# A causal mask moved from TensorE's accumulation to an integer multiply on GpSimd, and one mean product moved behind the products with W_v

## Chip, cores and metric

The kernel runs as one program on the eight cores of one Trainium2 chip. Each core gets the 2,048 tokens of one of two batch items and hands back the 512 tokens that it owns. The metric is device time in microseconds of the slowest of the eight cores, as a median over runs; the profile shows one execution.

## What is computed

The reference, cut to its steps (the layer norm has no weights; `x` is 2 x 2048 x 256):

```python
x = x + attn_a(layernorm(x))   # linear attention, 16 heads of 64: q @ (k^T v) * scale @ W_o^T, no softmax
x = x + ffn(layernorm(x))      # x @ weight^T + pooled(x) @ disha
x = x + attn_b(layernorm(x))   # rope, 16 heads of 16, causal softmax attention, wo
x = x + ffn(layernorm(x))
# in attn_b:
scores = jnp.where(causal, scores, jnp.finfo(scores.dtype).min)
attn = jax.nn.softmax(scores, axis=-1)
```

## The kernel before

It is written engine by engine; every wait on a semaphore (`pe.wait_ge(p_ok, s + 1)`) stands in the code, and each engine runs its list in order.

**Front.** While x arrives tile by tile, PE forms the 256 x 256 Gram matrix of the normalised x (L1014) and turns the tiles (L851). Then come the weight products: Gram with W_v (`t1`, L1035), with W_k (`kvT`, L1048), W_o (`u_sb`, L1056), W_q (L1064), which give `m_sb`, the linear attention as one 256 x 256 matrix. The FFN's weights are `weff = weight^T + disha`; GpSimd adds the two (L364) once both have arrived. Their column mean is a product with a constant matrix (L1022), and DVE subtracts it (L752), so that the FFN can be applied to x that isn't normalised. Before, the mean product stands between the last Gram group and the last turn of tiles.

**Middle.** For four groups of 512 tokens: residual adds, norms, FFN, keys, queries and values, rope. Keys and queries are split in three bf16 parts (high, middle, low) and put in row stacks (`kst`, `qst`) by DMAs that SP issues. GpSimd, DVE and ACT share this work; GpSimd's last items are `rotated(3)` (L397), `rest(3)` (L401), `low(3)` (L407).

**Softmax attention.** Work is cut in eight blocks (`BLOCKS`: two halves of the core's own queries, 256 each, by four units of 4 heads), and each block in steps of one key tile of 128 keys: 8 steps in each block of the first half, 16 in each of the second, 96 in all (`STEPS`). For a step s:

- PE, `scores(s)` (L987): four matmuls, one a head, into two PSUM banks. On a *diagonal* step (`diagonal(s)`, 64 of the 96: all of the first half, every second one of the second half) part of the 128 keys lies after part of the queries, in a stripe of 32 query columns at `off = step_offset(s)`. There a second matmul of each head, identity times `mask_k` (L991), adds -1e30 to what is not to be seen.
- ACT (L591): one exponential over the four heads, PSUM to `prob` in SBUF, columns `off` to 256.
- PE, `weigh(s)` (L1004): four matmuls of values times `prob`, added up over the block.

PE works on pairs: scores(s), scores(s+1), some maxima, weigh(s-2), weigh(s-1), some more maxima. The maxima (L944 on PE, then L704 or L701 on DVE, 160 banks of them through a ring of three) find each query's largest score for later blocks; `maxima_plan` spreads them over the steps, and the last are done by step 71. At the end of a block's maxima DVE forms the negative maxima (`block_maxima`: L741, L743, L745), a row that SP copies into `qst` by DMA. After the last step DVE and PE bring the context through wo, the norm and the FFN.

## Time and profile before

| | |
|---|---|
| median of 3 runs | 277.24 us (276.88 to 277.36) |
| the profiled execution: its own time | 278.92 us |
| its span, slowest core (core 0) | 276.8 us |
| spans of the other seven cores | 272.3 to 274.8 us |
| PE busy | 241.8 us, 87% |
| DVE busy | 178.5 us, 64% |
| ACT busy | 133.0 us, 48% |
| GpSimd (POOL) busy | 47.6 us, 17%, 37 instructions |

The profile shows the slowest core unless a core is named. PE is TensorE's matmuls, PEld its weight loads; POOL is GpSimd. "L591" is line 591 of the kernel. Times in a timeline are from the span's start. A matmul's recorded length includes its way through the array, so matmuls that follow each other are compared by their starts.

### The profile page before, as it was taken

The page shows a single profiled execution, that of the slowest core. Times are in us where ns is not written, and L with a number is a line of the kernel's source. Part 1 is how long each engine was busy: PE and PEld are TensorE (multiplying, and loading weights), DVE is VectorE, ACT ScalarE, POOL GpSimd, SP SyncE. Part 2 cuts the span into 40 slices and gives each one's busy share as a digit, 9 for nine tenths or more (in the row PEclk, how much of TensorE's full clock was granted, in tenths as well). Part 3 has the DMA queues.
Part 4 walks back from the last instruction along what each step waited for, and adds up shares of the span by engine and source line. Part 5 has one row for each costly group of instructions (what it writes and reads, how often), then busy time and mean ns, then how long its engine had stood idle before and what let it go on. Part 6 is the DMA issues. An engine that isn't in the chain of part 4 may idle for free.

```text
span 276.8 us, 6744 instructions; the slowest of 8 cores (272.3 to 276.8 us)
## 1 busy us (share of the span) xinstructions
PE 241.8 (87%) x2673; PEld 165.3 (60%) x2673; DVE 178.5 (64%) x465; ACT 133.0 (48%) x218; POOL 47.6 (17%) x37
## 2 busy tenths in 40 slices
PE   0997999999999988698596989899999999899964
PEld 0895478788767664444243556566565666566643
DVE  3531131478817988868879699879889889133225
ACT  2781230031683465734417253566576675754640
POOL 4001000000014345749904203000000000000000
PEclk9998999999999999999959599999999999999989
DMA  5999940000000936602914560000000000000011
GB/s 158 281 282 285 307 172 2 18 1 0 4 0 0 207 80 166 119 0 59 210 22 109 130 149 4 4 3 2 3 3 2 3 4 2 3 0 4 2 38 38
DMA packets 21072, 19.88 MB, mean 72 GB/s; under 512 B 7986, under 2 KB 20018, under 8 KB 20914
## 3 DMA queue, kind: packets, MB, share of 16 engines
q1 hardware_dynamic: 21042, 19.46, 26.9%
q8 instruction: 22, 0.36, 0.6%
q14 instruction: 8, 0.07, 0.1%
HBM read 10.37 MB, written 0.52 MB: 39 GB/s over the span
## 4 chain that ended last, share of the span: by engine, by line
PE 56%; DVE 22%; DMA 7%; ACT 7%; issue 4%; SPq 3%; POOL 0%; DVEq 0%; ACTq 0%
PE ps L987 11%; PE ps L869 11%; PE ps L944 10%; PE ps L1004 7%; DVE pm L704 7%; DMA region_k<-in_disha 6%; DVE ps L701 3%; PE ps L851 3%; PE ps L1035 3%; PE ps L1064 3%; DVE nmb L745 2%; ACT region_p L591 2%; PE ps L923 2%; DVE region_p L677 2%; PE ps L917 1%
## 5 line engine op out<-in xcount | busy, mean ns | idle before, releaser
L591 ACT ACTIVATE region_p<-ps 128x1024 f32<-128x1024 f32 (+3 forms) x96 | 69.1, 772 | 57.0 <-PE ps L987 30.1
L704 DVE TENSOR_REDUCE pm<-ps 128x1 f32<-128x512 f32 x96 | 62.6, 686 | 12.4 <-PE ps L944 12.1
L944 PE MATMUL ps<-region_k,qst 96*32 96x512 bf16 (+3 forms) x640 | 48.6, 368 | 11.8 <-DVE pm L701 7.8
L987 PE MATMUL ps<-qst,region_k 98*128 98x256 bf16 (+7 forms) x384 | 45.3, 243 | 1.2 <-ACT region_p L591 1.1
L987 PEld LDWEIGHTS ps<-qst,region_k 98*128 98x128 bf16 x384 | 33.5, 99 | 12.3 <-ACT region_p L591 5.9
L1004 PE MATMUL ps<-region_p,vu 128*17 128x256 f32 (+7 forms) x768 | 40.0, 329 | 0.2 <-ACT region_p L591 0.2
L701 DVE CUSTOM_DVE_ANT_0 ps<-ps,masks 128x128 f32<-128x128 f32 (+1 forms) x64 | 31.1, 495 | 4.3 <-PE ps L944 3.9
L944 PEld LDWEIGHTS ps<-region_k,qst 96*32 96x32 bf16 x640 | 13.9, 96 | 28.7 <-DVE pm L701 14.4
L1004 PEld LDWEIGHTS ps<-region_p,vu 128*17 128x17 f32 x768 | 20.4, 100 | 17.2 <-issue 2.5
L991 PE MATMUL ps<-mask_k,ident_b 128*128 128x32 bf16 x256 | 28.1, 182 | 0.0
L991 PEld LDWEIGHTS ps<-mask_k,ident_b 128*128 128x128 bf16 x256 | 22.0, 97 | 0.4
L869 PE MATMUL ps<-wqkvo,region_t 128*128 128x256 f32 x80 | 20.3, 396 | 0.1
L1014 PE MATMUL ps<-region_k 128*128 128x256 f32 (+1 forms) x64 | 13.1, 366 | 7.5 <-ACT region_k L505 7.5
L378 POOL TENSOR_TENSOR region_p<-region_p,region_r 128x1024 f32<-128x1024 f32 x4 | 9.4, 2356 | 52.6 <-ACT region_p L473 52.6
L441 ACT ACTIVATE region_p<-ps 128x512 f32<-128x512 f32 x16 | 8.7, 586 | 19.2 <-PE ps L851 19.2
L869 PEld LDWEIGHTS ps<-wqkvo,region_t 128*128 128x128 f32 x80 | 15.0, 197 | 3.1 <-issue 1.0
L1014 PEld LDWEIGHTS ps<-region_k 128*128 128x128 f32 x64 | 11.5, 219 | 8.6 <-issue 7.4
L869 PE MATMUL ps<-m_sb,region_p 128*128 128x256 f32 x64 | 14.4, 380 | 0.6 <-DVE m_sb L772 0.6
L917 PE MATMUL ps<-region_t,wqkvo 128*128 128x512 f32 x32 | 14.8, 599 | 0.0
L869 PE MATMUL ps<-weff,region_p 128*128 128x256 f32 x64 | 14.5, 380 | 0.0
L869 PEld LDWEIGHTS ps<-m_sb,region_p 128*128 128x128 f32 x64 | 12.0, 190 | 2.5 <-ACT m_sb L530 1.0
L869 PEld LDWEIGHTS ps<-weff,region_p 128*128 128x128 f32 x64 | 11.9, 190 | 1.9 <-issue 0.4
(113 smaller groups left out, 296.9 us busy)
## 6 DMA issues: line engine op xcount, KB each, us to landing
region_k<-hml SPq DMA_DIRECT2D x24, 256.0 KB, 3.4
region_r<-in_rope SPq DMA_DIRECT2D x1, 2048.0 KB, 16.5
x<-in_x SPq DMA_DIRECT2D x3, 512.0 KB, 9.1
qst<-hml SPq DMA_DIRECT2D x24, 64.0 KB, 3.0
region_k<-in_wvT_a SPq DMA_DIRECT2D x1, 1024.0 KB, 14.7
region_k<-in_wkT_a SPq DMA_DIRECT2D x1, 1024.0 KB, 16.3
region_k<-in_woT_a SPq DMA_DIRECT2D x1, 1024.0 KB, 17.7
region_k<-in_wq_a SPq DMA_DIRECT2D x1, 1024.0 KB, 21.4
```

The costliest lines, as they stand in the source:

```text
L378: pool.tensor_tensor(kc[g % 2][:, :, 0:GTOK], kf[:, :, 0:GTOK], rope[:, 0:1, cols].to_broadcast([P, KC, GTOK]), ALU.mult).then_inc(cos_ok, 1)
L441: act.activation(to[:, :, half * 2 * P:(half + 1) * 2 * P], ps[:, TP + i % 2, :].rearrange("p (c t) -> p c t", c=KC), ACT.Copy).then_inc(t ...
L591: act.activation(prob[:, s % SLOTS_P, :, off:], ps[:, bank:bank + 2, :].rearrange("p b (h t) -> p (b h) t", t=QB)[:, :, off:], ACT.Exp, sc ...
L701: dve.tensor_tensor_reduce(bank[:, 0:keys], bank[:, 0:keys], mask_q[:, GTOK - keys:], 1.0, 3 * NEG, ALU.add, ALU.max, to).then_inc(mx_done, 1)
L704: dve.tensor_reduce(to, bank, AX.X, ALU.max).then_inc(mx_done, 1)
L869: last = pe.matmul(ps[:, bank, (j % 2) * D:(j % 2 + 1) * D], lhsT[:, c, j * P:(j + 1) * P], w[:, c, :], start=(c == chunks[0]), stop=(c == ...
L917: last = pe.matmul(ps[:, bank, :], wk[:, c, n * P:(n + 1) * P], xt[:, c, :], start=(c == 0), stop=(c == KC - 1))
L944: last = pe.matmul(ps[h * COLS:(h + 1) * COLS, bank, 0:keys], qst[0:KROWS, u * HG + h, (j * GT + a) * OT:(j * GT + a + 1) * OT], kst[0:KRO ...
L987: last = pe.matmul(to[:, off:], kst[:, u * HG + h, kb * P:(kb + 1) * P], qst[:, u * HG + h, half * QB + off:(half + 1) * QB], start=True, ...
L991: last = pe.matmul(to[:, off:off + OT], ident_b[:, :], mask_k[:, :], start=False, stop=True)
L1004: last = pe.matmul(ps[h * COLS:h * COLS + VW, OV, off:QB], vu[:, kb, u * HG + h, :], prob[:, s % SLOTS_P, h, off:], start=(kb == 0), stop= ...
L1014: last = pe.matmul(ps[:, KB + c, c * P:D], tile[:, c * P:(c + 1) * P], tile[:, c * P:D], start=(g == 0 and j == 0), stop=(g == GROUPS - 1 ...
```

## The change

On diagonal steps the mask matmul of each head is gone: `scores` is four matmuls on every step. Masking is now done behind the exponential. `seen` is a table of 0 and 1 (int32, 128 x 32), made once by DVE from the mask table. GpSimd multiplies the stripe of 32 columns of all four heads (128 x 4 x 32 elements of `prob`, read as int32) by it in place, once for each of the 64 diagonal steps (`hide_future`), after `p_ok` of the step, and `weigh(s)` of a diagonal step waits for `hid_ok` as well as for `p_ok`. As GpSimd runs in order, `rest(3)`, `low(3)` and the bias add on the core's own rows now stand at fixed places between these multiplies. The bf16 copy `mask_k` is gone.

Apart from that, the mean product of `weff` moves behind the products with W_v, into bank KB, and the wait on the centred weights moves from ahead of the W_k products to ahead of the W_q products.

```diff
-    mask_k = sb("mask_k", [P, OT], BF16)
+    seen = sb("seen", [P, OT], I32)
...
-        rest(3)
-        low(3)
-        pool.wait_ge(own_in, 16 * (GT + 1))
-        pool.tensor_tensor(xo, xo, wo_bias..., ALU.add).then_inc(own_bias, 1)
+        def hide_future(s):
+            pool.wait_ge(p_ok, s + 1)
+            off = step_offset(s)
+            tile = prob[:, s % SLOTS_P, :, off:off + OT].bitcast(I32)
+            pool.tensor_tensor(tile, tile, seen[:, :].unsqueeze(1).to_broadcast([P, HG, OT]), ALU.mult).then_inc(hid_ok, 1)
+
+        pool.wait_ge(seen_ok, 1)
+        for s in range(len(STEPS)):
+            if s == FIRST_STEP[UNITS]:
+                pool.wait_ge(own_in, 16 * (GT + 1))
+                pool.tensor_tensor(xo, xo, wo_bias..., ALU.add).then_inc(own_bias, 1)
+            if s == 7:
+                rest(3)
+            if s == 10:
+                low(3)
+            if diagonal(s):
+                hide_future(s)
...
-        dve.wait_ge(mean_ok, 1)                     # ahead of the copies of the Gram matrix
-        dve.tensor_tensor(weff, weff, ps[:, MB, 0:D]..., ALU.subtract).then_inc(weffc_ok, 1)
+        dve.wait_ge(mean_ok, 1)                     # behind the copies of t1
+        dve.tensor_tensor(weff, weff, ps[:, KB, 0:D]..., ALU.subtract).then_inc(weffc_ok, 1)
...
+        dve.tensor_scalar(seen[:, :], masks[:, GTOK:], 0.0, None, ALU.is_ge).then_inc(seen_ok, 1)
...
-                                 qst[...], start=True, stop=not diagonal(s))
-                if diagonal(s):
-                    last = pe.matmul(to[:, off:off + OT], ident_b[:, :], mask_k[:, :], start=False, stop=True)
+                                 qst[...], start=True, stop=True)
...
             pe.wait_ge(p_ok, s + 1)
+            if diagonal(s):
+                pe.wait_ge(hid_ok, HIDDEN[s])
...
-        pe.wait_ge(weff_ok, 1)                      # behind the last Gram group
-        pe.wait_ge(const_ok, 4)
-        for c in range(KC):
-            last = pe.matmul(ps[:, MB, 0:D], mean_w, weff[:, c, :], ...)
-        last.then_inc(mean_ok, 1)
         turn_first(GROUPS - 1)
...
+        pe.wait_ge(weff_ok, 1)                      # behind the products with W_v
+        pe.wait_ge(const_ok, 4)
+        for c in range(KC):
+            last = pe.matmul(ps[:, KB, 0:D], mean_w, weff[:, c, :], ...)
+        last.then_inc(mean_ok, 1)
         pe.wait_ge(wk_in, 16)
-        pe.wait_ge(weffc_ok, 1)
```

PE's queue in the front, before: behind the last Gram matmul (L1014) the mean product waits for `weff_ok`, and all that follows stands behind it.

```order
L1014 MATMUL ps<-region_k 128x128
L1022 MATMUL ps<-weff,region_t 128x256 [waits const_ok,weff_ok]
L1022 MATMUL ps<-weff,region_t 128x256
L851 MATMUL ps<-ident,region_k 128x128 [waits tr_sb]
L851 MATMUL ps<-ident,region_k 128x128 x3
...
L1027 MATMUL ps<-ident,region_k 128x128 [waits gram_sb]
L1035 MATMUL ps<-region_k 128x512 [waits tr_sb,wv_in]
...
L1048 MATMUL ps<-region_k 64x64 [waits t1_act,t1_dve,weffc_ok,wk_in]
```

The same place after the change (Gram is L1028 there, the turn L866, W_v L1044, the mean product L1050, W_k L1061):

```order
L1028 MATMUL ps<-region_k 128x128
L866 MATMUL ps<-ident,region_k 128x128 [waits tr_sb]
L866 MATMUL ps<-ident,region_k 128x128 x3
...
L1036 MATMUL ps<-ident,region_k 128x128 [waits gram_sb]
L1044 MATMUL ps<-region_k 128x512 [waits tr_sb,wv_in]
...
L1044 MATMUL ps<-region_k 128x512 x4
L1050 MATMUL ps<-weff,region_t 128x256 [waits const_ok,weff_ok]
...
L1061 MATMUL ps<-region_k 64x64 [waits t1_dve,t1_act,wk_in]
```

The mean product went from ahead of the turn to behind the eight matmuls with W_v, and the wait for the centred weights left the W_k row.

PE's queue in a pair of steps of the second half, before: a full step, then a diagonal one, whose four score matmuls alternate with four mask matmuls.

```order
L987 MATMUL ps<-qst,region_k 128x256 [waits p_ok]
L987 MATMUL ps<-qst,region_k 128x256 x3
L987 MATMUL ps<-qst,region_k 128x192 [waits p_ok]
L991 MATMUL ps<-mask_k,ident_b 128x32
L987 MATMUL ps<-qst,region_k 128x192
...
L1004 MATMUL ps<-region_p,vu 17x256 [waits p_ok]
L1004 MATMUL ps<-region_p,vu 17x256 x3
L1004 MATMUL ps<-region_p,vu 17x224 [waits p_ok]
L1004 MATMUL ps<-region_p,vu 17x224 x3
```

A pair after the change (scores are L1002 there, the maxima L959, the products with the values L1018):

```order
L1002 MATMUL ps<-qst,region_k 128x256 [waits p_ok]
L1002 MATMUL ps<-qst,region_k 128x256 x3
L1002 MATMUL ps<-qst,region_k 128x96 [waits p_ok]
L1002 MATMUL ps<-qst,region_k 128x96 x3
L959 MATMUL ps<-region_k,qst 32x512 [waits part_out1,part_out2,part_out0,mx_done]
...
L1018 MATMUL ps<-region_p,vu 17x256 [waits p_ok]
L1018 MATMUL ps<-region_p,vu 17x256 x3
L1018 MATMUL ps<-region_p,vu 17x128 [waits hid_ok,p_ok]
L1018 MATMUL ps<-region_p,vu 17x128 x3
```

The mask rows are gone, and the product with the values of the diagonal step has a second wait.

GpSimd's queue at its end, after the change; before, the rows without L429 (the multiply) stood there alone, one behind the other. L400 is `rotated(3)`, L404 `rest(3)`, L410 `low(3)`, L435 the bias add.

```order
L400 TENSOR_TENSOR region_p<-region_p 128x1280 [waits sin_ok,cos_ok]
L429 TENSOR_TENSOR region_p<-region_p,seen 128x4x32 [waits p_ok,seen_ok]
L429 TENSOR_TENSOR region_p<-region_p,seen 128x4x32 [waits p_ok] x6
L404 TENSOR_TENSOR region_p<-region_p,hml 128x1280 [waits hi_ok]
L429 TENSOR_TENSOR region_p<-region_p,seen 128x4x32 [waits p_ok] x3
L410 TENSOR_TENSOR hml<-region_p,hml 128x1280 [waits mid_ok]
L429 TENSOR_TENSOR region_p<-region_p,seen 128x4x32 [waits p_ok] x22
L435 TENSOR_TENSOR region_r<-region_r 128x1024 [waits own_in]
L429 TENSOR_TENSOR region_p<-region_p,seen 128x4x32 [waits p_ok] x32
```

The multiply of step 7 now stands behind `rest(3)`, and `low(3)` behind the multiplies of steps 7 to 9.

## Rows read from the trace of the kernel before

**Rows 1.** Spans of the cores: us from first to last instruction, mean clock.

```profile
core 0: 276.8 us, clock 0.963
...
core 7: 274.8 us, clock 0.969
```

**Rows 2.** Windows, core 0: busy us of each engine, PE clock, DMA share, GB/s.

```profile
162.70:174.90 12.20, 10.79 (x213) 6.80 (x211) 11.75 (x31) 5.17 (x10) 2.36 (x1) 1.00 0.16 35
174.90:186.30 11.40, 10.54 (x212) 6.78 (x209) 9.27 (x26) 7.15 (x12) 0.00 (x0) 1.00 0.02 4
...
197.56:217.41 19.85, 19.55 (x340) 12.04 (x341) 17.41 (x43) 12.80 (x17) 0.00 (x0) 1.00 0.01 2
```

**Rows 3.** Waits from 197.56 to 237.26, core 0: total us, times, longest.

```profile
DVE pm L704 <- PE ps L944: 4.6, 14, 0.5
...
PE ps L944 <- DVE pm L704: 0.3, 1, 0.3
```

**Rows 4.** Timeline of the front, core 0: start, us, engine, line, idle before.

```profile
23.43 1.26 POOL L364 TENSOR_TENSOR weff<-weff,region_k 128x512 f32<-128x512 f32 x1 [19.30 <-DMA region_k<-in_disha]
...
24.74 1.79 PE L1022 MATMUL ps<-weff,region_t 128*128 128x256 f32 x4 [2.01 <-POOL weff L364]
...
26.33 1.91 PE L851 MATMUL ps<-ident,region_k 128*128 128x128 f32 x8
...
29.02 7.11 PE L1035 MATMUL ps<-region_k 128*128 128x512 f32 x16 [0.56 <-ACT region_p L441]
```

**Rows 5.** One window of the front, core 0, columns as in Rows 2.

```profile
26.00:28.00 2.00, 2.00 (x10) 1.79 (x9) 1.22 (x3) 0.58 (x1) 0.00 (x0) 0.50 0.98 233
```

**Rows 6.** Timeline of the front, core 7, PE alone.

```profile
24.11 1.13 PE L1022 MATMUL ps<-weff,region_t 128*128 128x256 f32 x4 [0.43 <-POOL weff L364]
25.08 1.04 PE L851 MATMUL ps<-ident,region_k 128*128 128x128 f32 x8
...
26.95 7.11 PE L1035 MATMUL ps<-region_k 128*128 128x512 f32 x16
```

**Rows 7.** Timeline, core 0: the scores of steps 64 and 65.

```profile
223.57 0.72 PE L987 MATMUL ps<-qst,region_k 98*128 98x256 bf16 x5
...
224.16 0.27 PE L987 MATMUL ps<-qst,region_k 98*128 98x256 bf16 x1
...
224.27 0.18 PE L991 MATMUL ps<-mask_k,ident_b 128*128 128x32 bf16 x1
224.29 0.27 PE L987 MATMUL ps<-qst,region_k 98*128 98x256 bf16 x1
```

**Rows 8.** Timeline of GpSimd, core 0: a 256-element multiply.

```profile
126.72 0.73 POOL L381 TENSOR_TENSOR region_p<-region_p,region_r 128x256 f32<-128x256 f32 x1
```

**Rows 9.** Timeline, core 0: DVE's L745 beside two instructions of GpSimd.

```profile
135.56 2.88 POOL L397 TENSOR_TENSOR region_p<-region_p 128x1280 f32<-128x1280 f32 x1
...
135.66 2.80 DVE L745 TENSOR_TENSOR nmb<-nm,nmb 128x8 bf16<-128x8 f32 x1
...
147.49 2.61 POOL L401 TENSOR_TENSOR region_p<-region_p,hml 128x1280 f32<-128x1280 f32 x1 [9.05 <-ACT hml L489]
147.56 2.57 DVE L745 TENSOR_TENSOR nmb<-nm,nmb 128x8 bf16<-128x8 f32 x1
```

**Rows 10.** Timeline of PE, core 0: weigh(6) and weigh(7).

```profile
151.07 0.58 PE L1004 MATMUL ps<-region_p,vu 128*17 128x160 f32 x16
```

**Rows 11.** Timeline, core 0: steps 74 to 77, no maxima left.

```profile
237.31 1.41 ACT L591 ACTIVATE region_p<-ps 128x1024 f32<-128x1024 f32 x2 [0.67 <-PE ps L987]
...
237.47 0.84 PE L1004 MATMUL ps<-region_p,vu 128*17 128x256 f32 x16
...
239.03 1.30 ACT L591 ACTIVATE region_p<-ps 128x1024 f32<-128x1024 f32 x2 [0.32 <-PE ps L987]
```

**Rows 12.** Timeline, core 0: the last two exponentials and products.

```profile
263.35 1.19 ACT L591 ACTIVATE region_p<-ps 128x1024 f32<-128x1024 f32 x2 [0.43 <-PE ps L987]
...
264.43 0.69 PE L1004 MATMUL ps<-region_p,vu 128*17 128x256 f32 x16 [0.25 <-ACT region_p L591]
```

More of the change, by code:

```diff
@@ L16 @@
 BF16 = mybir.dt.bfloat16
+I32 = mybir.dt.int32
 ACT = mybir.ActivationFunctionType
@@ L94, in diagonal @@
     return kb >= JA * BLOCKS[n][0]
+HIDDEN = [sum(diagonal(r) for r in range(s + 1)) for s in range(len(STEPS))]
 def tiles_of(u, j):
@@ L255, in core_program @@
     wv_in, wk_in, wo_in, wq_in = (sem(n) for n in ("wv_in", "wk_in", "wo_in", "wq_in"))
-    ffn_in, layer_in, rope_in, ones_in, own_in, mask_ok = (
-        sem(n) for n in ("ffn_in", "layer_in", "rope_in", "ones_in", "own_in", "mask_ok"))
+    ffn_in, layer_in, rope_in, ones_in, own_in, seen_ok = (
+        sem(n) for n in ("ffn_in", "layer_in", "rope_in", "ones_in", "own_in", "seen_ok"))
     const_ok, ident_ok, weff_ok, mean_ok, weffc_ok = (sem(n) for n in ("const_ok", "ident_ok", "weff_ok", "mean_ok", "weffc_ok"))
@@ L271, in core_program @@
     mx_ok, mx_done, nm_ok, m_in = (sem(n) for n in ("mx_ok", "mx_done", "nm_ok", "m_in"))
-    sc_ok, p_ok, pv_ok, o_done, rec_ok = (sem(n) for n in ("sc_ok", "p_ok", "pv_ok", "o_done", "rec_ok"))
+    sc_ok, p_ok, hid_ok, pv_ok, o_done, rec_ok = (sem(n) for n in ("sc_ok", "p_ok", "hid_ok", "pv_ok", "o_done", "rec_ok"))
     own_bias, c_tr, c_sb, wo_ok, x3_ok, ff_ok, y_ok, stored = (
@@ L364, in _ @@
         pool.tensor_tensor(weff[:, :, :], weff[:, :, :], dsh, ALU.add).then_inc(weff_ok, 1)
-        pool.wait_ge(layer_in, LAYER)
-        pool.tensor_copy(mask_k[:, :], masks[:, GTOK:]).then_inc(mask_ok, 1)
         pool.wait_ge(rope_in, 16)
@@ L987, in scores @@
                 last = pe.matmul(to[:, off:], kst[:, u * HG + h, kb * P:(kb + 1) * P],
-                                 qst[:, u * HG + h, half * QB + off:(half + 1) * QB], start=True, stop=not diagonal(s))
-                if diagonal(s):
-                    last = pe.matmul(to[:, off:off + OT], ident_b[:, :], mask_k[:, :], start=False, stop=True)
+                                 qst[:, u * HG + h, half * QB + off:(half + 1) * QB], start=True, stop=True)
             last.then_inc(sc_ok, 1)
@@ L1018, in _ @@
                 turn_first(g)
-        pe.wait_ge(weff_ok, 1)
-        pe.wait_ge(const_ok, 4)
-        for c in range(KC):
-            last = pe.matmul(ps[:, MB, 0:D], mean_w, weff[:, c, :], start=(c == 0), stop=(c == KC - 1))
-        last.then_inc(mean_ok, 1)
         turn_first(GROUPS - 1)
@@ L1037, in _ @@
             last.then_inc(t1_ok, 1)
+        pe.wait_ge(weff_ok, 1)
+        pe.wait_ge(const_ok, 4)
+        for c in range(KC):
+            last = pe.matmul(ps[:, KB, 0:D], mean_w, weff[:, c, :], start=(c == 0), stop=(c == KC - 1))
+        last.then_inc(mean_ok, 1)
         pe.wait_ge(wk_in, 16)
-        pe.wait_ge(weffc_ok, 1)
         for n in range(2):
@@ L1059, in _ @@
         pe.wait_ge(wq_in, 16)
+        pe.wait_ge(weffc_ok, 1)
         for r in range(PAIRS):
@@ L1106, in _ @@
         pe.wait_ge(ones_in, 16)
-        pe.wait_ge(mask_ok, 1)
         for s, (n, kb) in enumerate(STEPS):
```

6 lines of the change are left out of this document (3 added, 3 removed).

## The prediction

> **What bounds the kernel now.** I read the cores' spans first, then windows of the attention, then who waits for whom, then the timeline at the places that the change touches. Core 0 is the slowest of the profiled execution, 2.0 us behind core 7, the next [rows 1]. The execution took 278.92 us at a span of 276.8 us, so 2.1 us lie around the span. The median of the runs shown is 277.24 us: less 2.1, that is a span of 275.1 us, about what core 7 has. So I take it that core 0's extra delay belongs to the profiled execution and mostly not to the timed runs.
>
> From 162.7 to 174.9 us (steps 16 to 23) DVE is busy 11.75 of 12.20 us: DVE bounds there. From 174.9 to 186.3 us PE has 10.54 and DVE 9.27 of 11.40 us. In the second half of the queries one block of sixteen steps takes 19.85 us, with PE busy 19.55 and DVE 17.41 [rows 2]. In two such blocks DVE waits 4.6 us for PE's maxima, and PE only 0.3 us for DVE [rows 3]. The reader should see the bound pass from DVE to PE at about step 24. From step 72 on no maxima are left, and PE and ACT alternate: an exponential pair starts every 1.72 us (237.31, 239.03), made of the full exponential, then the next scores [rows 11].
>
> **The front, core 0.** GpSimd's sum of the FFN weights ends at 24.69 us, because disha landed late, and PE has stood still for 2.01 us for it, from 22.73 us; mean product, turn and flip follow, and the W_v products start at 29.02 us [rows 4]. The granted clock in that stretch is 0.50, the 1.2 GHz level, behind that idle time [rows 5]; the mean product has 1.79 us of PE there against 0.97 us from start to start on core 7 (24.11 to 25.08) at the upper level [rows 6]. After the change the turn starts at 22.73 us. On core 7 the turn starts at 25.08 and the W_v products at 26.95, 1.87 us later [rows 6]; so here they start at 24.6 instead of 29.0 us, 4.4 us earlier, and the mean product is paid back behind them at 0.97 us. Net 3.5 us for core 0. On core 7 the wait was 0.43 us: Gram ends at 23.68, W_v starts at 25.55 instead of 26.95, 1.4 us earlier, less 0.97: 0.4 us [rows 6]. The centring on DVE is needed ahead of the W_q products alone, with the W_k and W_o products between, so it costs nothing; without that cover it would cost its 0.69 us. The slowest core thus has 276.8 - 3.5 = 273.3 us against 274.8 - 0.4 = 274.4 us: the end is set by the others, at about 274.5 us.
>
> **The masks on PE.** 64 diagonal steps with four mask matmuls each, 256 in all, are removed. In step 65 score and mask together take 0.13 us from start to start (224.16 to 224.29). Five full scores and the first pair's wait lie between 223.57 and 224.16, so five scores take at most 0.59 us, 0.12 each; with the mask between the last two taken out it is about 0.11 [rows 7]. A mask so costs 0.02 to 0.03 us; I take 0.027, 6.9 us of PE for all. How much reaches the end, by steps:
> - 0 to 15, 64 masks, 1.7 us: six steps lie ahead of the long stalls of DVE, which set the time [rows 9]; of the rest I take 0.7.
> - 16 to 23, 32 masks, 0.9 us: DVE bounds, 0.2 us.
> - 24 to 31, 32 masks, 0.9 us: 0.6.
> - 32 to 71, 80 masks, 2.2 us: PE bounds and DVE has 4.6 us of waits in two blocks to give; 1.9.
> - 72 to 79 and 88 to 95, 32 masks, 0.9 us: the alternation with ACT runs over the full scores, the masks are in the short ones; 0.
> - 80 to 87, 16 masks, 0.4 us: 0.3.
>
> Sum 3.7 us. Bounds: all of it, 6.9, and with DVE taking the place of PE everywhere, 1.0.
>
> **The multiply on GpSimd.** 128 elements a partition. GpSimd's two-input instructions take 0.73 us for 256 elements [rows 8], 1.26 for 512 [rows 4] and 2.88 for 1,280 [rows 9]: 2.1 ns an element above some 0.18 us, so 0.45 us for 128. No row shows an int32 multiply. From below, half of the 256-element row is 0.36 us; from above, one slowed as much as the whole of that row is long would be 1.2 us (0.45 + 0.73). I take 0.45, since element count is all that the nearest rows differ in, plus 0.1 us for the two semaphores. That is 0.55 us between the exponential and weigh(s). In PE's order a whole scores(s+1) and weigh of the step before lie between. The margin is smallest in the alternation: the exponential pair begun at 237.31 ends at 238.72, weigh(74) and weigh(75) come one period of 1.72 us behind the group begun at 237.47, at 239.2, and the second of them half a group of 0.84 us later, at about 239.6 [rows 11]. The result is there at 239.3: 0.3 us of cover. Elsewhere in the second half the cover is over 1 us. Only at the very end is it bare: the last exponential ends at 264.54, the last product would start with the 264.43 group's second part [rows 12] at about 264.9 and now starts at 265.1; with its wait, +0.3 us.
>
> **What is moved on GpSimd.** `rest(3)` stood at 147.49 to 150.10 us and now holds back the multiply of step 7 to 150.6; PE's weigh(6) and weigh(7) ran at 151.07 anyway, because PE waited for DVE [rows 9, 10]. `low(3)` goes behind the multiplies of steps 7 to 9, which lie in the time in which ACT forms the middle part and GpSimd waits for it. Its parts go to SP's queue at the same time as before, so SP's DMAs shift by 0.1 us at most. The bias add falls between the multiplies of steps 31 and 33, with two exponentials between. Cost 0.
>
> **DVE beside GpSimd.** DVE's L745, 128 x 8 elements, took 2.80 us beside GpSimd's L397 and 2.57 us beside L401, and ended with them [rows 9]. So DVE instructions with two SBUF operands wait out what GpSimd has running. The two long ones stay, as the same instructions meet. Five later blocks' L743 and L745 can each meet a multiply of 0.45 us: at most 4.5 us, at even odds of some 0.2 a piece and where DVE does not bound, 0.2 us. "GPSIMD Engine Reference" of the Trainium skill, in its key points, says that GpSimd shares SBUF interfaces with VectorE and contends with its two-port modes and its instructions with two SBUF inputs. By that rule the 64 multiplies are a danger to DVE, and the rows of L745 agree with it; the maxima read PSUM and go free. If each of the ten met one in full the sum would be 4.3 us worse.
>
> **Sum.** Slowest span 274.5 - 3.7 + 0.3 + 0.2 = 271.3 us, with 2.1 around it 273.4 us for an execution like the profiled one (278.92 before). Against the median, where core 0's delay is not there: 277.24 - 0.4 (core 7's front) - 3.2 = 273.6. I forecast 273.5 us.
>
> **Rivals.**
> - DVE takes PE's place in the whole attention: 1.0 us of the masks stays, 0.5 is given back, 0.4 from the front: 276.3 us. For it: 11.75 of 12.20 us, and 17.41 of 19.85 [rows 2]. Against it: the 4.6 us of waits [rows 3].
> - The multiply is slow, over its cover. Point of decision: from 0.45 + 0.3 = 0.75 us on, each of the eight pairs of steps 72 to 79 and 88 to 95 is late by the excess. At 1.2 us, the upper bound, 8 x 0.45 = 3.6 us and 0.75 at the end: 277.9 us, slower. At 1.5 us it is 280.6. "GPSIMD Engine Reference", § Performance versus the Vector engine, states about 2.6 cycles an element for two inputs, and its table of engine selection tells to leave such work to VectorE. By it 128 elements are 0.28 us by an estimate, beside dispatch, so it speaks against the engine but not for this rival's price.
> - More than the sum: a long stall of L745 falls out (it starts only 0.07 us behind L401 [rows 9]; then the multiply of step 7 holds PE, which leaves some 0.7 us), or timed runs have core 0's delay too (2 us): 271.5 us.
> - Nothing moves: the gains are DVE's waits, and the end stays: 277.1 us.
>
> **How the numbers follow.** Forecast 0.60, DVE as bound 0.13, slow multiply 0.12, more 0.10, nothing 0.05. The range reaches from the second gain, 271.3, to DVE's case, 276.5; beyond it are the slow multiply and the nothing case, 0.17, and little at the low end. The measurement tells about 0.2% (0.55 us) from no change. Faster by more: 0.60 + 0.10 + most of 0.13 = 0.81; same 0.08; slower 0.11.
>
> **What would show it.** A front without PE's wait for L364's sum, W_v at about 24.6 us on a core with a late disha and clock 1.00. A multiply of 0.45 us. Blocks of 19.85 us at 18.9 to 19.1 us, DVE's waits for PE in two of them down to about 3 us. An exponential pair still every 1.72 us in steps 72 to 79. It is wrong if PE waits on GpSimd ahead of the products with the values, if DVE instructions other than L743 and L745 grow, or if the multiply takes over 0.75 us.

## The result, and the profile after

The changed kernel takes 274.47 us (median), the kernel before 277.3 us on the same chip: ratio 0.9887, 95% interval 0.9846 to 0.9929. The profiled execution took 273.4 us, against 278.92 before. Some executions of both kernels had one die at a lower clock throughout and are left out; where too few are left for a ratio, kernels are compared by the mean span of the undisturbed cores, with its standard error of 0.1 to 0.5 us.

The cores' spans (columns as in [rows 1]):

```profile
core 0: 271.6 us, clock 0.962
core 1: 271.1 us, clock 0.969
...
core 6: 268.6 us, clock 0.968
core 7: 270.9 us, clock 0.962
```

All cores are shorter, core 0 by 5.2 us and core 7 by 3.9 us. The multiply, as the page groups it (busy us, mean ns of one, idle time ahead):

```profile
L429 POOL TENSOR_TENSOR region_p<-region_p,seen 128x128 int32<-128x128 int32 x64 | 28.6, 456 | 87.1 <-ACT region_p L606 87.1
L1018 PE MATMUL ps<-region_p,vu 128*17 128x256 f32 (+7 forms) x768 | 40.7, 332 | 0.5 <-ACT region_p L606 0.4 <-POOL region_p L429 0.2
```

One multiply takes 0.456 us, and PE of core 0 waited for a multiply 0.2 us in the whole kernel, all of it at the last product. On the other seven cores it is 0.9 us, for a reason that comes below. GpSimd itself waits: 87.1 us for exponentials.

The front of core 0, where [rows 4] stood before:

```profile
23.23 1.04 PE L866 MATMUL ps<-ident,region_k 128*128 128x128 f32 x8
25.09 7.11 PE L1044 MATMUL ps<-region_k 128*128 128x512 f32 x16 [0.66 <-ACT region_p L456]
32.03 1.03 PE L1050 MATMUL ps<-weff,region_t 128*128 128x256 f32 x4
32.99 2.08 PE L1061 MATMUL ps<-region_k 128*64 128x64 f32 x64
```

The products with W_v start 1.86 us behind the turn, and the mean product takes 0.96 us from start to start behind them.

A block of sixteen steps and the stretch in which PE bounds (columns as in [rows 2]), and who waits for whom from 191 to 230 us (as in [rows 3]), core 0:

```profile
192.00:211.20 19.20, 18.91 (x315) 11.00 (x311) 17.44 (x43) 12.85 (x18) 3.66 (x8) 1.00 0.01 3
```

```profile
DVE pm L719 <- PE ps L959: 2.4, 8, 0.4
```

The block is 0.65 us shorter (19.85 before). PE has 0.64 us less in it, DVE the same 17.4. DVE's waits for PE fell from 4.6 us in two blocks to 2.4 us in these 39 us; PE still bounds.

The alternation behind the last maxima, answering to [rows 11]:

```profile
231.87 1.41 ACT L606 ACTIVATE region_p<-ps 128x1024 f32<-128x1024 f32 x2 [0.68 <-PE ps L1002]
...
233.59 1.30 ACT L606 ACTIVATE region_p<-ps 128x1024 f32<-128x1024 f32 x2 [0.32 <-PE ps L1002]
```

An exponential pair starts every 1.72 us, as before. The end, answering to [rows 12]:

```profile
257.82 1.19 ACT L606 ACTIVATE region_p<-ps 128x1024 f32<-128x1024 f32 x2 [0.43 <-PE ps L1002]
...
258.89 0.63 PE L1018 MATMUL ps<-region_p,vu 128*17 128x256 f32 x8 [0.35 <-ACT region_p L606]
...
259.09 0.46 POOL L429 TENSOR_TENSOR region_p<-region_p,seen 128x128 int32<-128x128 int32 x1 [1.17 <-ACT region_p L606]
...
259.69 0.25 PE L1018 MATMUL ps<-region_p,vu 128*17 128x32 f32 x8 [0.17 <-POOL region_p L429]
```

The product with the last values waits for the multiply; DVE's copy behind it starts 2.18 us after the last exponential pair, before 1.87 us: 0.31 us at the end.

**Two things that the forecast didn't have** show when the attention is cut at the start of the last instruction (L745 before, L760 now) of each block's negative maxima. The stretches are named by the steps at which these maxima are due; times in us, one core of each sort:

```
                       2-8    8-16  16-24  24-40  40-56  56-72  to the end
before, core 7         11.7    15.8  12.4   20.6   19.9   19.8   40.9
after, core 7          11.8    13.6  12.0   21.6   19.1   19.2   40.9
after, core 3          11.5    14.8  12.1   19.9   19.1   19.2   40.9
```

First, the stretch from step 8 to 16 takes 13.6 us on cores 1, 2, 5 and 7 and 14.8 or 14.9 us on the others, where 15.8 to 16.1 us were usual before. Two things have changed there. The second long stall of L745 [rows 9] is gone on seven cores: their L760 takes 0.17 us, and `rest(3)` starts 0.04 or 0.05 us behind it. Only on core 0 is `rest(3)` first, at 143.73, and L760 takes 2.50 us. In the stall's place PE waits 0.76 us for the multiply of step 7, which stands behind `rest(3)`. Core 7:

```profile
144.60 0.17 DVE L760 TENSOR_TENSOR nmb<-nm,nmb 128x8 bf16<-128x8 f32 x1
144.65 2.61 POOL L404 TENSOR_TENSOR region_p<-region_p,hml 128x1280 f32<-128x1280 f32 x1 [0.70 <-ACT hml L504]
...
147.82 0.25 PE L1018 MATMUL ps<-region_p,vu 128*17 128x32 f32 x8 [0.76 <-POOL region_p L429]
```

The stall does not tell 13.6 from 14.8 us, as cores 3, 4 and 6 have neither the stall nor the shorter stretch. What differs is how long the granted clock is 0.50 behind this place (core 7, then core 3):

```profile
150.00:152.00 2.00, 2.00 (x24) 0.72 (x20) 1.70 (x6) 0.82 (x2) 2.00 (x3) 0.50 0.51 130
152.00:154.00 2.00, 2.00 (x38) 1.18 (x26) 1.67 (x6) 0.35 (x1) 0.09 (x1) 0.91 0.26 55
```

```profile
152.00:154.00 2.00, 2.00 (x22) 1.23 (x15) 1.28 (x4) 0.00 (x0) 0.00 (x0) 0.50 0.48 119
154.00:156.00 2.00, 2.00 (x39) 1.17 (x38) 1.37 (x5) 1.08 (x2) 0.76 (x2) 0.74 0.84 219
```

With the stall (core 0) or without it (3, 4 and 6) the stretch takes 14.8 or 14.9 us when the clock stays low that long, and 1.3 us less on the four cores on which it rises earlier.

Second, the stretch from step 24 to 40 takes 19.9 us on three cores (3, 4 and 6) and 21.5 to 21.7 us on five; before it took 20.6 us. DVE, GpSimd and PE of core 0 at its start, and windows of 2 us:

```profile
170.73 0.94 POOL L429 TENSOR_TENSOR region_p<-region_p,seen 128x128 int32<-128x128 int32 x2 [1.32 <-ACT region_p L606]
...
170.81 0.41 DVE L760 TENSOR_TENSOR nmb<-nm,nmb 128x8 bf16<-128x8 f32 x1
```

```profile
171.36 0.22 PE L965 MATMUL ps<-ident_b,nmb 128*16 128x128 bf16 x1 [0.66 <-DVE nmb L760]
171.87 0.24 PE L959 MATMUL ps<-region_k,qst 96*32 96x128 bf16 x4 [0.29 <-DVE pm L719]
172.46 0.40 PE L959 MATMUL ps<-region_k,qst 96*32 96x512 bf16 x4 [0.36 <-DVE pm L719]
```

```profile
170.00:172.00 2.00, 1.05 (x29) 0.58 (x21) 1.90 (x7) 1.42 (x3) 0.91 (x2) 1.00 0.06 12
172.00:174.00 2.00, 1.64 (x28) 1.03 (x28) 1.49 (x5) 0.61 (x1) 0.00 (x0) 0.90 0.00 1
174.00:176.00 2.00, 2.00 (x25) 0.83 (x18) 1.16 (x4) 0.69 (x2) 0.87 (x2) 0.50 0.02 2
```

L760 waits out a multiply (0.41 us instead of 0.17), PE's row transpose waits 0.66 us for it, two shorter waits follow, and then the granted clock is 0.50, the 1.2 GHz level. On core 3 the same three waits of PE stand in its trace, 0.66, 0.29 and 0.36 us, and the clock stays at 1.00:

```profile
174.00:176.00 2.00, 2.00 (x42) 1.36 (x38) 1.79 (x6) 1.12 (x3) 0.87 (x2) 1.00 0.02 2
```

The difference, 21.5 or 21.6 against 19.9, is 1.6 to 1.7 us. The experiments are about these two places, and about what each part gave.

### The profile page after: what moved, and what is told of

Its sections match the earlier page's. It is cut to its first block, busy times and chain, and to the rows that moved or that the text cites. A ratio compares the mean times of both kernels' runs of the same rounds, so it can differ in the third digit from the quotient of the medians.

```text
span 271.6 us, 6355 instructions; the slowest of 8 cores (268.6 to 271.6 us)
## 1 busy us (share of the span) xinstructions
PE 236.4 (87%) x2417; PEld 158.1 (58%) x2417; DVE 178.8 (66%) x466; ACT 133.0 (49%) x218; POOL 75.9 (28%) x100
## 4 chain that ended last, share of the span: by engine, by line
PE 58%; DVE 19%; ACT 8%; issue 5%; POOL 4%; DMA 3%; SPq 1%; POOLq 0%; DVEq 0%; ACTq 0%
PE ps L884 11%; PE ps L1002 10%; PE ps L959 9%; PE ps L1018 7%; DVE pm L719 7%; PE ps L1028 5%; PE ps L866 4%; PE ps L1044 3%; PE ps L1078 3%; DVE ps L716 2%; DMA qst<-hml 2%; ACT region_p L606 2%; PE ps L938 2%; DVE region_p L692 2%; ACT hml L504 1%
## 5 line engine op out<-in xcount | busy, mean ns | idle before, releaser
L959 PE MATMUL ps<-region_k,qst 96*32 96x512 bf16 (+3 forms) x640 | 49.1, 368 | 12.7 <-DMA qst<-hml 5.8
L429 POOL TENSOR_TENSOR region_p<-region_p,seen 128x128 int32<-128x128 int32 x64 | 28.6, 456 | 87.1 <-ACT region_p L606 87.1
L1002 PE MATMUL ps<-qst,region_k 98*128 98x256 bf16 (+7 forms) x384 | 40.1, 248 | 1.9 <-ACT region_p L606 1.7
L1018 PE MATMUL ps<-region_p,vu 128*17 128x256 f32 (+7 forms) x768 | 40.7, 332 | 0.5 <-ACT region_p L606 0.4
L1002 PEld LDWEIGHTS ps<-qst,region_k 98*128 98x128 bf16 x384 | 30.3, 100 | 13.4 <-ACT region_p L606 6.1
L959 PEld LDWEIGHTS ps<-region_k,qst 96*32 96x32 bf16 x640 | 14.6, 96 | 31.9 <-DVE pm L716 16.5
L1018 PEld LDWEIGHTS ps<-region_p,vu 128*17 128x17 f32 x768 | 20.7, 100 | 16.8 <-issue 3.2
L1028 PE MATMUL ps<-region_k 128*128 128x256 f32 (+1 forms) x64 | 13.8, 379 | 7.1 <-ACT region_k L520 7.1
L1028 PEld LDWEIGHTS ps<-region_k 128*128 128x128 f32 x64 | 12.0, 226 | 8.4 <-issue 7.0
L456 ACT ACTIVATE region_p<-ps 128x512 f32<-128x512 f32 x16 | 8.6, 587 | 15.0 <-PE ps L866 14.9
L884 PE MATMUL ps<-m_sb,region_p 128*128 128x256 f32 x64 | 14.4, 380 | 0.6 <-DVE m_sb L786 0.6
L932 PE MATMUL ps<-region_t,wqkvo 128*128 128x512 f32 x32 | 14.8, 599 | 0.0
L410 POOL TENSOR_TENSOR hml<-region_p,hml 128x1280 bf16<-128x1280 f32 x4 | 10.5, 2614 | 7.4 <-ACT hml L511 7.2
## 6 DMA issues: line engine op xcount, KB each, us to landing
region_r<-in_rope SPq DMA_DIRECT2D x1, 2048.0 KB, 15.4
region_k<-in_wkT_a SPq DMA_DIRECT2D x1, 1024.0 KB, 15.4
region_k<-in_woT_a SPq DMA_DIRECT2D x1, 1024.0 KB, 15.8
```

What stands on the lines that cost most here:

```text
L410: pool.tensor_tensor(hml[:, 2, :, :], kc[g % 2], hml[:, 1, :, :], ALU.subtract).then_inc(low_ok, 1)
L429: pool.tensor_tensor(tile, tile, seen[:, :].unsqueeze(1).to_broadcast([P, HG, OT]), ALU.mult).then_inc(hid_ok, 1)
L884: last = pe.matmul(ps[:, bank, (j % 2) * D:(j % 2 + 1) * D], lhsT[:, c, j * P:(j + 1) * P], w[:, c, :], start=(c == chunks[0]), stop=(c == ...
L932: last = pe.matmul(ps[:, bank, :], wk[:, c, n * P:(n + 1) * P], xt[:, c, :], start=(c == 0), stop=(c == KC - 1))
L959: last = pe.matmul(ps[h * COLS:(h + 1) * COLS, bank, 0:keys], qst[0:KROWS, u * HG + h, (j * GT + a) * OT:(j * GT + a + 1) * OT], kst[0:KRO ...
L1002: last = pe.matmul(to[:, off:], kst[:, u * HG + h, kb * P:(kb + 1) * P], qst[:, u * HG + h, half * QB + off:(half + 1) * QB], start=True, ...
```

## Experiments

Each chip's runs of the kernel before have a mean span of 273.85 to 274.19 us, so differences of mean spans are given against those of the same chip. "Changed kernel" is the kernel behind the diff.

**1. The front alone.** The kernel before with the front's part of the diff:

```diff
-        pe.wait_ge(weff_ok, 1)          # behind the last Gram group
-        for c in range(KC): last = pe.matmul(ps[:, MB, 0:D], mean_w, ...)
...
+        for c in range(KC): last = pe.matmul(ps[:, KB, 0:D], mean_w, ...)   # behind the products with W_v
```

> The kernel before with the mean product behind the products with W_v, masks as before. Theory: a typical core gains 0.4 us there and a core whose disha lands late 3.5 us, so the median falls by 0.4 to 1 us, to 276.3 to 276.9 us; the W_v products start 1.85 us behind the last turn on every core, at clock 1.00. Rival: the front carries most of the change's 3 us, and the median falls by 2 us or more, since timed runs have late cores too.

Ratio 0.9962 (0.9946 to 0.9978), mean span 273.17 us, 0.9 under the kernel before. The stretches of the attention from step 16 on are those of before (12.4, 20.6, 19.9 us), and in the profiled execution PE waits for the sum of the FFN weights on no core. The gain is near the upper end of the expectation, far from the rival's 2 us.

**2. The masks alone.** The changed kernel with the front of before (the inverse of that diff).

> The change without its front: masks by GpSimd's multiply, mean product where it was. Theory: 2.0 to 2.8 us faster than before, at 274.5 to 275.3 us, and a 16-step block of the second half takes 19.15 us instead of 19.85. Rival (the front carries the gain): within 1 us of before. In both the stretch from step 24 to step 40 shows whether the halved clock that five of eight cores of the changed kernel have there comes with the masks' change (20.6 us before; 21.5 with it, 19.9 without) or from the front's new times.

Mean span 272.55 us, 1.5 under before; there is no ratio for this kernel, and the expected 2.0 to 2.8 us were not reached. The stretches are those of the changed kernel: 13.6 or 14.4 to 14.8 from step 8 to 16 on five of six undisturbed cores, 19.9 (cores 0, 2, 5) or 21.5 and 21.6 us (1, 3, 4) from 24 to 40, then 19.1. Both surprises thus come with the masks' part of the change, not with the front.

**3. Multiply as in the change, and matmuls of zeros at the masks' places on PE.** The output is unchanged, as the zeros add nothing.

```diff
-                                 qst[...], start=True, stop=True)
+                                 qst[...], start=True, stop=not diagonal(s))
+                if diagonal(s):
+                    last = pe.matmul(to[:, off:off + OT], ident_b[:, :], zeros_k[:, :], start=False, stop=True)
```

> The changed kernel with 256 mask matmuls put back on PE that add a table of zeros, the masking itself still by the multiply. Theory: PE's time is what the masks cost, so this loses all of that gain: 0.7 us in each block of the second half (19.85 again), 2.5 to 4 us in all, 277 to 278.5 us. Rival: PE's saved time is not what is gained; then it stays within 1 us of 274.5. For the clock: if fewer matmuls let it fall at steps 24 to 28, no core shows the halved clock there (20.6 us from step 24 to 40 on all eight); if DVE's L760, which now waits out a multiply (0.41 us instead of 0.17), is the cause, the cores still show 21.5.

Ratio 0.995 (0.991 to 0.9989), mean span 273.68 us, 0.4 under before: the gain is all but gone, as the theory had it. It holds the front's gain and the multiply's cost; against the front alone it is 0.5 us longer, with a standard error of 0.2. The stretches are 16.0, 12.4, 20.6, 19.8 us on core 0, as before. The DVE instruction at step 24 takes 0.17 us on every core, so it meets no multiply, and the clock stays at 1.00 there on the four undisturbed cores: with PE's work back both surprises are gone, although all 64 multiplies run.

**4. No masking multiply.** It leaves out the masking, so future keys count in the diagonal stripes.

```diff
-            if diagonal(s):
-                hide_future(s)
...
-            if diagonal(s):
-                pe.wait_ge(hid_ok, HIDDEN[s])
```

> The changed kernel without the 64 multiplies and without the wait on them: keys after a query are not masked out in the softmax, so its output differs. Theory: the multiply is covered but for the end: 0.3 to 0.5 us faster than the changed kernel, the last product 0.3 us earlier. Rival: the multiplies hold DVE or PE at many places and cost 1 us or more. For the clock at steps 24 to 28: L760 takes 0.17 us again; if its hold was the cause, no core falls to half there; if the missing mask matmuls are, five or so of eight still do.

Ratio 0.9858 (0.9805 to 0.9911), mean span 269.57 us, 4.5 under before. From step 24 to 40 it takes 19.7 us on every undisturbed core: L758 (L760 of the changed kernel) takes 0.17 us at step 24, PE's transpose waits 0.42 us instead of 0.66, and the clock stays at 1.00. Against experiment 5 that is 1.5 us by the differences to before, where 0.3 to 0.5 us were expected: the rival, 1 us or more, is right. In the profiled executions it is 1.6 us faster than experiment 5 from step 24 to 40, 1.7 us faster from step 72 to the end (39.3 against 41.0 us on average) and 1.0 us slower from step 2 to 24. So little of the multiply's price is PE waiting for it; most lies in two stretches in which the clock falls with it on most cores and seldom or never without it. For the second, at the end, no run shows why.

**5. The changed kernel again**, on the chip of the three runs that follow.

> The changed kernel itself, for the spans of its undisturbed cores on the chip of this batch. By both theories 1.0 to 1.3% faster than before, 274 to 275 us when before is 277 to 278; the cores that show the halved clock between step 24 and step 40 take 21.5 us there, the others 19.9.

Times 274.70, 275.57 and 277.86 us; mean span 270.88 us, 3.0 under before. Seven of eight cores have 21.5 or 21.6 us from step 24 to 40, one 19.9; six have 13.6 from 8 to 16. The parts, 0.9 us for the front and 1.5 us for the masks, sum to 2.4 us against 3.0 here on another chip; the standard error of that difference is 0.5 us.

**6. PE's row transpose last in its step**, so that DVE's L760 has more time.

```diff
-        at[MAXIMA_END[n] + 1].insert(0, ("rows", n))
+        at[MAXIMA_END[n] + 1].append(("rows", n))
```

> The changed kernel with PE's transpose of each block's row of maxima (and DVE's copy of it) at the end of its step's maxima instead of at their head, so that PE has maxima to do while DVE's L760 waits out a multiply. Theory (PE's idle stretch behind L760's wait lets the clock fall at step 24): no core shows the halved clock there, 19.9 us on all, mean span of undisturbed cores 0.8 to 1.2 us lower than the changed kernel's. Rival (the clock falls there for want of the mask matmuls, whatever waits): the dip stays on half of the cores and the mean span within 0.3 us.

The theory is right on the place: 19.8 us on seven cores, 21.3 on one. L760 still takes 0.40 us, but PE's wait at that place is 0.20 us. It is wrong on the total: times of 274.21 and 274.77 us, mean span 271.12 us against 270.88. From step 16 to 24 it takes 12.4 us instead of 12.0, and 13.0 to 15.4 on the cores (1, 4, 5, 6) that had 13.5 to 14.3 from step 8 to 16.

**7. The multiply of step 7 ahead of `rest(3)`**, so that neither DVE's L760 nor PE's product of step 7 has to wait for it.

```diff
-            if s == 7:
-                rest(3)
             if diagonal(s):
                 hide_future(s)
+            if s == 7:
+                rest(3)
```

> The changed kernel with the multiply of step 7 ahead of rest(3) on GpSimd. Theory: rest(3) starts 0.7 us later, DVE's L760 of step 8 is through before it on all eight cores (0.17 us instead of up to 2.5), and weigh(7) isn't held: from the third to the fourth block's maxima 12.0 to 13.6 us on all cores instead of 13.6 to 14.9, 1 to 2 us off the mean span. Rival: the parts of the last token group come 0.7 us later and the maxima that need them wait, so that nothing is gained.

Both waits are out on all cores: L760 takes 0.17 us, PE no longer waits for that multiply, and the clock stays at 1.00, with 11.8 to 12.0 us from step 8 to 16. The next stretch takes 14.0 to 15.7 us instead of 12.0, and the mean span is 271.56 us, no gain, as the rival had it. What ends PE's idle time there is a transfer (timeline of core 0: start, us, idle time ahead):

```profile
155.40 0.83 PE L959 MATMUL ps<-region_k,qst 96*32 96x512 bf16 x12
158.88 0.62 PE L959 MATMUL ps<-region_k,qst 96*32 96x512 bf16 x4 [2.64 <-DMA qst<-hml]
```

PE waits 2.64 us for query rows that come by DMA, 2.1 to 2.8 us on the eight cores, and the clock falls to 0.50 behind it. In the changed kernel's first profiled execution no core waits for rows there; its stretch from step 8 to 16 is 1.6 us longer or more. From step 8 to 24 together it takes 25.8 to 27.7 us here, and 25.6 to 27.0 us in that execution, so taking these waits out gives nothing.

**8. Each multiply twice**, with a wait between the two; the table is 0 and 1, so the second changes nothing.

```diff
+            for again in range(1):
+                pool.tensor_tensor(tile, tile, seen[...], ALU.mult).then_inc(again_ok, 1)
+                again_at[0] += 1
+                pool.wait_ge(again_ok, again_at[0])
             pool.tensor_tensor(tile, tile, seen[...], ALU.mult).then_inc(hid_ok, 1)
```

> The changed kernel with each of the 64 multiplies done twice in a row (0 and 1, so the second changes nothing), with a wait between: 1.0 us for 0.46. By the prediction's cover of 0.3 us in steps 72 to 79 and 88 to 95 each of those eight pairs is late by 0.25 us and the end by 0.55: 2.5 us slower than the changed kernel. Rival: PE's order hides more than that, only the end pays: 0.6 to 1 us slower; or DVE's L758 and L760 meet the longer multiplies more often: 4 us.

Mean span 273.59 us, 2.7 over the changed kernel (experiment 5), 0.3 under the kernel before. At step 24 DVE's L766 happens to take 0.17 us on all cores, PE's transpose waits 0.20 to 0.22 us, and the clock stays at 1.00; the stretch takes 20.7 to 20.9 us.

The total is what the expectation said, 2.5 us, but not for its reason. It had all eight pairs of the alternation late by 0.25 us and the end by 0.55. PE does wait for GpSimd in the alternation now (core 0):

```profile
236.20 0.46 POOL L435 TENSOR_TENSOR region_p<-region_p,seen 128x128 int32<-128x128 int32 x1
236.80 0.36 PE L1024 MATMUL ps<-region_p,vu 128*17 128x96 f32 x8 [0.26 <-POOL region_p L435]
```

But there are three such waits on a core, of 0.17 to 0.26 us, not eight, and with the end (PE waits 0.70 us for the last multiply instead of 0.17) the stretch from step 72 takes 41.5 us on average against 41.0 in experiment 5. So most pairs have more cover than 0.3 us. Most of the loss, in the profiled executions, is from step 2 to 16: 27.6 us against 25.5 on average. There six of the eight cores wait 1.3 us for the multiply of step 7:

```profile
150.24 0.25 PE L1024 MATMUL ps<-region_p,vu 128*17 128x32 f32 x8 [1.29 <-POOL region_p L435]
```

**9. Zeros on PE in steps 20 to 27 alone** (32 of 256 matmuls), to give PE work around step 24.

```diff
-                                 qst[...], start=True, stop=True)
+                                 qst[...], start=True, stop=not (diagonal(s) and 20 <= s < 28))
+                if diagonal(s) and 20 <= s < 28:
+                    last = pe.matmul(to[:, off:off + OT], ident_b[:, :], zeros_k[:, :], start=False, stop=True)
```

> The changed kernel, with the mask matmuls back on PE in the diagonal steps 20 to 27 alone (32 of the 256), and with a table of zeros, so they add nothing; GpSimd's multiply does the masking as in the change. It puts 32 x 0.027 = 0.9 us of work on PE around the block boundary at step 24, where in the changed kernel PE stands still 0.66 us at its row transpose and the granted clock then is 0.50 on most cores. Theory: that clock drop costs 1.6 us, and it comes only because PE has too little work ahead of that idle time. With the zeros back the idle time is shorter, the clock stays at 1.00 on most cores, the stretch between the negative maxima of step 24 and step 40 takes 20.2 us instead of 21.5, the one ahead of it 12.0 to 12.4, and the mean span is 0.5 to 1.0 us under that of the changed kernel, 0.1 to 0.2 of it given back for the extra work. Rival one, the drop is set by the idle time alone, with no part for the work: 21.5 us in that stretch as before and a mean span 0.3 us longer. Rival two, what is saved there is lost at another boundary, as in the kernel with the row transpose last: 20.2 us there, but the mean span within 0.3 us.

Mean span 269.71 us, 4.5 under before, more than the theory's gain. Both undisturbed cores of the profiled execution have 12.2 and then 19.9 us. Neither has a meeting at step 24: DVE's instruction takes 0.17 us.

**10. Edits 7 and 9 together**, zeros in steps 14 to 27.

> The changed kernel with the multiply of step 7 ahead of rest(3), and with matmuls of zeros at the masks' places in steps 14 to 27 (56 of 256, 1.5 us of PE). In the kernel with the first of these edits alone the stretch from the negative maxima of step 7 to step 16 was 12.0 us instead of 13.6 to 14.9, but the next 14.0 to 15.7 instead of 12.0, with a clock of 0.50 at some 160 us behind PE's idle time, and the one after 21.5 on half the cores. Theory: what was given back there is the clock; with work on PE the stretches are 12.2, 12.6 and 20.2 us, and the mean span is about 2 us under that of the changed kernel. Rival: what was given back is DVE's work and the wait for the rows that come by DMA, which more work on PE doesn't touch; then the second stretch stays at 14 us or over, and the mean span is within 0.5 us of the changed kernel.

The rival held on two of the four undisturbed cores: 12.0 and 16.2 us on core 7, 12.2 and 14.4 on core 2, with PE waiting 2.5 and 2.0 us for the query rows. Cores 3 and 6 have 15.1 and 12.4 us: on core 3 `rest(3)` starts at 144.57, 0.12 us ahead of DVE's L762, which then takes 2.51 us, so the stall is back by another hair. From step 24 to 40 all four have 19.9 us; the mean span is 271.52 us, 2.7 under before.

**11. Edits 6 and 7, and DVE's negative maxima behind the bank of maxima of their step.**

```diff
-            if s in MAXIMA_END[1:]:
-                block_maxima(MAXIMA_END.index(s))
             for item in BESIDE[s]:
                 bank_of_maxima(item)
+            if s in MAXIMA_END[1:]:
+                block_maxima(MAXIMA_END.index(s))
```

> The changed kernel with three moves: the multiply of step 7 ahead of rest(3), PE's row transpose last in its step, and DVE's negative maxima behind the bank of maxima of their step. Theory of the clock: each of the moves shifts PE's idle time at the block boundaries and none takes it away, so the mean span is within 0.7 us of the changed kernel. Rival: the stalls of DVE are what costs, and with all of them out the stretches are 12.0, 12.2 and 19.9 us, which is 1.5 to 2.5 us under the changed kernel and the fastest of all.

Mean span 270.69 us, 3.5 under before, so within 0.7 us of the changed kernel, as the first theory had it. But the clock didn't fall at step 24 on any of the six undisturbed cores: L760 takes 0.17 us there, the stretch 19.5 us, although PE's transpose waits 0.79 us. So the length of that one wait does not decide. (Its cuts stand later in the step, so the other stretches are not compared.)

**12. Experiment 9 once more, on another chip.**

> The changed kernel with matmuls of zeros at the masks' places in the diagonal steps 20 to 27 once more, on another chip, since its first run gave no time of eight undisturbed cores. There its mean span was 4.5 us under that of the kernel before, against 3.0 us for the changed kernel in the run that repeated it. Theory of the clock at step 24: the same again, a ratio to the kernel before of 0.983 to 0.986 (the changed kernel had 0.9887), 19.9 us between the negative maxima of steps 24 and 40 on every undisturbed core. Rival, the 1.5 us were the chip's: a ratio of 0.988 to 0.990.

Times 272.04, 275.29 and 275.42 us; ratio 0.9837 (0.9742 to 0.9932), mean span 269.63 us, 4.4 under before. All eight cores have 19.9 us from step 24 to 40. The same place in its trace, core 5 (PE, windows as in [rows 2], DVE):

```profile
171.20 0.22 PE L967 MATMUL ps<-ident_b,nmb 128*16 128x128 bf16 x1
171.71 0.24 PE L961 MATMUL ps<-region_k,qst 96*32 96x128 bf16 x4 [0.29 <-DVE pm L721]
```

```profile
170.00:172.00 2.00, 1.55 (x35) 0.81 (x31) 1.90 (x7) 1.71 (x3) 0.91 (x2) 1.00 0.06 12
174.00:176.00 2.00, 2.00 (x42) 1.31 (x34) 1.97 (x6) 1.01 (x3) 0.88 (x2) 1.00 0.02 2
```

```profile
170.89 0.17 DVE L762 TENSOR_TENSOR nmb<-nm,nmb 128x8 bf16<-128x8 f32 x1
```

PE is busy 1.55 us instead of 1.05 of the first 2 us, the transpose no longer shows a wait, and on all eight cores L762 takes 0.17 us, not 0.41. The zeros thus also shift DVE out of the multiply's way, and this run can't part the two. In the profiled execution (275.29 us) core 4 waited 3.4 us for query rows, took 16.7 us from step 16 to 24, and set the time, which is one way in which the times of this run spread.

Over all experiments the place at step 24 reads so, by undisturbed cores of the profiled executions:

```
DVE's instruction at step 24   kernels                                       cores   clock fell
0.40 or 0.41 us (a meeting)    after, exps. 2, 5, 6, 7                         38      20
0.17 us (none)                 before, exps. 1, 3, 4, 8, 9, 10, 11, 12         52       0
```

The 38 cores part further by PE's wait behind the meeting: with 0.66 us of it (the changed kernel, experiments 2, 5 and 7) the clock fell on 19 of 30, with 0.20 us (experiment 6) on 1 of 8.

By mean span this version (experiments 9 and 12) beats the changed kernel by 1.4 to 1.5 us (4.4 and 4.5 under before, against 3.0 in experiment 5, with a standard error near 0.4). The ratios, 0.9837 and 0.9887, have intervals that overlap, so by the time of the slowest core the lead isn't shown.

## Why the prediction was right, and where it wasn't

Forecast 273.5 us, measured 274.47, inside the range, and "faster" was the likeliest sign. For an execution like the profiled one it had 273.4 us, and that took 273.4. That this agrees to the tenth is luck: the other executions took 274.11 and 274.83 us, and terms of the sum missed in both directions. The mechanism of most of the gain, mask matmuls off PE where PE bounds, is right: with matmuls of zeros in their places only 0.4 us of 3.0 are left (experiment 3).

- **What bounds.** Right: PE from step 32 on. A block lost 0.65 to 0.7 us for its 32 masks, 0.02 us for each where 0.027 was taken, and just under the forecast (0.75 to 0.95); DVE's waits for PE fell to 2.4 us, forecast about 3. The rival with DVE in PE's place is out.
- **The front.** The late disha of core 0 was not there in the profiled execution after, so the 3.5 us for it can't be checked. The wait is gone from PE's queue, W_v starts 1.86 us after the turn (forecast 1.87). Alone it gave 0.9 us of mean span against 0.4 forecast for a typical core. That the mean also holds cores with a late disha like core 0's would explain the rest, but isn't shown.
- **The multiply.** Right: 0.456 us against 0.45, taken from a line through float rows of GpSimd; the int32 type costs nothing extra. The period of 1.72 us stayed, and the end got 0.31 us for 0.3. The cover of 0.3 us in the alternation holds for a few pairs only: with each multiply doubled PE waits there at three places of a core and not at eight (0.17 to 0.26 us, expected 0.25), and the stretch from step 72, end included, grew by 0.5 us on average, not 2.5 (experiment 8). By the same rows the slow-multiply rival was priced too high.
- **Steps 8 to 23, missed.** The step "the two long ones stay, as the same instructions meet" failed for the second of them. Before, `rest(3)` started 0.07 us ahead of L745 [rows 9]; with the masks gone DVE gets there first on seven of eight cores, by 0.04 or 0.05 us. Then the multiply of step 7 holds PE for 0.76 us, against "Cost 0" in the part on what is moved on GpSimd. The prediction's rival of more than the sum had just this pair, some 0.7 us left by the multiply, and by the stretches the exchange gives nothing: 14.9 us with the stall, 14.8 or 14.9 without it. What the sum lacked is the clock, which is at 0.50 for a shorter time on cores 1, 2, 5 and 7 and gives 1.3 us there. Steps 8 to 23 gave 1.3 to 1.6 us on cores 0, 3, 4 and 6 and 2.6 to 2.9 us on 1, 5 and 7, for 0.9 forecast for steps 0 to 23; core 2, where this stretch took 12.9 us before, lost 0.3 us. Experiment 7 shows why no more is to be had: behind these waits lies one for the query rows.
- **Steps 24 to 31, missed.** The prediction gave 0.6 us of gain there and 0.2 us to all of DVE's meetings with a multiply. The one meeting at step 24 costs DVE 0.24 us, and that was the right size; the term left out what hangs on it. PE's transpose waits for it, and the clock falls to 0.50 on five of eight cores (seven in experiment 5): 1.6 us each time, a net loss of 0.9 to 1.0 us on those cores where a gain was forecast. The fall came only with the meeting: on 52 cores without it the clock never fell there, on 38 with it 20 times. That PE's wait is the way from the one to the other is likely by experiment 6, where the meeting stays and the wait is short, but not shown. That all 52 hold the clock with the masks' work on PE (experiments 3, 9, 12) as without it (4, 8, 11) says that lighter work alone doesn't bring the fall either.
- **Moves on GpSimd, their queue and SP's.** Nothing of `low(3)` or the bias add shows on PE or DVE. `rest(3)` does, as said under steps 8 to 23, and with it came one of the prediction's own signs of being wrong: PE waits on GpSimd ahead of a product with the values, on seven of eight cores.

The meeting of L760 with a multiply is of the kind that the prediction cites from "GPSIMD Engine Reference" of the Trainium skill. "SBUF — State Buffer" of the Trainium skill, in its section of terms, says more exactly that the pair of ports is held for a full instruction and that the loser blocks altogether. The rows agree: of two multiplies of 0.46 us from 170.73 on, the first ends at 171.19, and L760, begun at 170.81, takes 0.41 us and ends at 171.22.

What stays open: why a meeting tips the clock on some cores and not on others, whether PE's waiting or what PE does ahead of it decides (experiment 11 waited 0.79 us and kept the clock), and why the clock is low for a shorter time on half of the cores from step 8 to 16. And the stretch from step 72 to the end takes 40.8 to 41.3 us on the cores of the changed kernel, but 39.0 to 39.1 on five of six without the multiply, and 39.3 or 39.4 on five of eight in experiment 12. On core 0 of the changed kernel the clock is 0.59 and 0.56 in the two windows from 262 to 266 us; on core 0 in experiment 12 it is 1.00 there. Before, seven cores have 40.6 to 40.9 and core 2 has 39.1. That fall is worth another 1.6 us and comes and goes; no run here says what decides it. It also means that a part of the lead of experiments 4 and 12 over the changed kernel is not step 24's.

## What to carry to other kernels

Work taken off PE pays where PE bounds, here 0.02 us a small matmul; elsewhere a new wait of 0.24 us on DVE came with a fall of PE's clock that cost nearly seven times as much, so look at the granted clock behind every wait of PE that the change leaves bare. A stall that hangs on a lead of some hundredths of a microsecond can fall either way after a change in the work ahead of it: price both outcomes, with what each leaves behind it. And before a stall is removed, look at what comes next in the queue, which may be a transfer that it had covered.

## What the runs showed of the hardware

- A wait of PE of 0.66 us, with two of 0.29 and 0.36 us behind it, was followed by a stretch at 0.50 on five of eight cores and not on cores 3, 4 and 6, with the same waits. "TensorE: Matmul & The Clock Gate" of the Trainium skill, in its part 1, says that the clock follows how busy the engine has lately been, looked at in steps that don't start with the kernel; two cores with the same waits at different times can by that differ. Whether this is why core 0 and core 3 did, no run here shows. The fall comes behind the idle time, not in it: in experiment 7, core 0, PE is busy 0.23 of 2 us from 156 us on at a clock of 1.00, and busy throughout from 160 to 162 us at 0.50.
- One such stretch costs 1.6 us, here at step 24 and, by core 2 and its neighbours before (39.1 against 40.7 us), at the end. From step 8 to 16 a shorter time at 0.50 is worth 1.3 us (13.6 against 14.9 us).
- GpSimd's multiply of 128 int32 elements takes 0.456 us, in line with its float rows [rows 8].
- DVE's instruction with two SBUF operands (L760) takes 0.17 us alone, 0.41 beside a multiply and 2.50 beside `rest(3)`: in these rows it ends with what GpSimd has running (143.86 + 2.50 = 146.36, `rest(3)` at 146.34).
